# Expert-weight transfers regrouped in an audio-tower kernel: layer 1 in the early recurrent blocks, layer 2 in the output stage

**Profiler page.** How to read it: one execution, slowest core, us unless ns; L and a number is a source line. 1 busy time by engine, 2 the same in 40 slices (tenths; PEclk the granted TensorE clock), 3 DMA queues, 4 the chain that set the end, 5 groups by cost and what they waited for, 6 DMA issues and landing times.

```text
span 702.9 us, 14885 instructions
## 1 busy us (share of the span) xinstructions
PE 545.7 (78%) x4424; PEld 392.6 (56%) x4425; DVE 386.9 (55%) x1498; ACT 348.8 (50%) x1169; POOL 270.0 (38%) x274
## 2 busy tenths in 40 slices
PE   6958999983187879488763589861689999999992
PEld 5724555560043444244332367751588999999981
DVE  5871433440355577566776378969444555555540
ACT  3633443450355588576786467750144444444441
POOL 0030314420542234443643344504255556555642
PEclk9969898885578899988995697985799999999997
DMA  4390367985796300543567843232122332233223
GB/s 131 85 297 4 80 101 110 192 148 77 101 193 161 91 14 19 87 69 61 88 101 112 192 69 79 60 114 81 31 33 48 52 50 47 47 52 52 45 41 106
DMA packets 91019, 61.84 MB, mean 88 GB/s; under 512 B 41951, under 2 KB 86480, under 8 KB 90928
## 3 DMA queue, kind: packets, MB, share of 16 engines
q0 software_dynamic: 24512, 27.83, 25.3%
q1 hardware_dynamic: 66448, 33.31, 20.2%
HBM read 43.92 MB, written 15.60 MB: 85 GB/s over the span
## 4 chain that ended last, share of the span: by engine, by line
PE 32%; DVE 10%; DMA 9%; issue 4%; ACT 3%; SPq 2%; POOL 1%; POOLq 0%; DVEq 0%; ACTq 0%
PE bank L1076 10%; PE bank L1060 7%; PE bank L1065 4%; DMA acc_d<-arena,idx 3%; DMA arena<-Gst 3%; PE bank L866 2%; PE bank L936 2%; DMA arena<-arena 2%; PE bank L926 1%; PE bank L1051 1%; DVE arena L1690 1%; SPq L660 1%; DMA arena<-xn_d,idx 1%; DMA PRS<-in_L_attn_b_up 1%; PE bank L960 1%
## 5 line engine op out<-in xcount | busy, mean ns | idle before, releaser
L514 POOL TENSOR_TENSOR PRS<-M,MY 96x512 f32<-96x512 f32 (+1 forms) x56 | 61.7, 1166 | 94.5 <-DVE M L1499 85.3
L591 POOL DMA_INDIRECT acc_d<-arena,idx x39 | 62.7, 1608 | 80.9 <-DVE arena L1734 68.6
L1076 PE MATMUL bank<-arena 128*128 x468 | 85.4, 332 | 3.2 <-issue 1.8
L936 PE MATMUL bank<-PRS,ident 128*96 128x512 f32 (+1 forms) x112 | 67.2, 687 | 20.2 <-POOL PRS L514 19.2
L1076 PEld LDWEIGHTS bank<-arena 128*128 128x128 f32 x468 | 75.0, 190 | 7.8 <-issue 6.6
L1719 DVE TENSOR_TENSOR arena<-bank,b1c 128x384 f32<-128x384 f32 x78 | 39.8, 552 | 55.5 <-PE bank L1065 55.5
L926 PE MATMUL bank<-PRS,ident 128*96 128x384 f32 (+5 forms) x96 | 37.0, 473 | 34.4 <-DVE PRS L1479 34.4
L1060 PE MATMUL bank<-arena 128*128 128x128 f32 x468 | 60.0, 279 | 1.4 <-DVE arena L1719 0.9
L1060 PEld LDWEIGHTS bank<-arena 128*128 128x128 f32 x468 | 58.4, 195 | 2.0 <-DVE arena L1719 1.1
L1281 ACT ACTIVATE arena<-bank 128x256 f32<-128x256 f32 x39 | 15.0, 383 | 85.9 <-PE bank L1052 85.9
L866 PEld LDWEIGHTS bank<-arena 64*32 64x32 f32 (+6 forms) x1536 | 33.2, 117 | 35.4 <-issue 18.1
(11 more groups left out here) (317 smaller groups left out, 1283.6 us busy)
## 6 DMA issues: line engine op xcount, KB each, us to landing
arena<-in_L_ffn_w_slow SPq DMA_DIRECT2D x8, 576.0 KB, 5.4
arena<-in_L_ffn_w_fast POOLq DMA_DIRECT2D x8, 576.0 KB, 7.4
arena<-in_L_ffn_h_fast POOLq DMA_DIRECT2D x8, 576.0 KB, 7.0
arena<-in_L_ffn_w_slow SPq DMA_DIRECT2D x4, 768.0 KB, 8.8
arena<-in_L_ffn_w_fast POOLq DMA_DIRECT2D x4, 768.0 KB, 13.0
arena<-in_L_ffn_h_fast POOLq DMA_DIRECT2D x4, 768.0 KB, 8.3
arena<-in_L_ffn_w_slow SPq DMA_DIRECT2D x8, 192.0 KB, 9.2
hmix_d<-arena SPq DMA_DIRECT2D x1, 1536.0 KB, 16.3
```

The source lines that it names most:

```text
L514: eng.tensor_tensor(PR[t % 2][0:R, BLK - 2:BLK - 2 + n, :], M2[:, t % 2, :].unsqueeze(1).broadcast_to([R, n, HD]), MY[:, t % 2, BLK + firs ...
L591: eng.indirect_dma_start(out=acc_d, out_offset=IndirectOffsetOnAxis(ap=idx[:, s:s + 1], axis=0), in_=YO[s % 4], in_offset=None, compute_op ...
L936: mm = eng.matmul(bank[(J + 1) % 2][0:R, HD * first:], ident[:, 0:R], PR[t % 2][:, BLK - 2:2 * BLK - 2 - first, :], start=False, stop=Fals ...
L1076: mm = eng.matmul(bank[7][:, 0:D], HT2[:, P * c:P * (c + 1)], W2[:, ds(e * (KH * D) + D * c, D)], start=c == 0, stop=c == KH - 1)
```

**Starting point.**

| what | us |
|---|---|
| median of three runs | 711.91 |
| the profiled execution, its span | 704.61, 702.9 |
| recurrent steps, first to last square of U (line 1188) | 181.3 to 382.9 |
| tiles of the output stage on GpSimd, first start to last end | 394.59 to 453.29 |
| start of SyncE's spread for blocks 1 to 7 (each in step 5 of the block ahead) | 207.88, 232.98, 259.67, 281.18, 310.87, 336.18, 358.69 |
| DMA share in 185 to 205, 258 to 284, 284 to 320, 400 to 430, 430 to 472 | 0.95, 0.09, 0.54, 0.45, 0.21 |
| DMA rate in the same stretches, GB/s | 185, 20, 81, 85, 62 |
| GpSimd idle between the two h_fast2 transfers behind tile 5 | 6.31 |

**Reference program.**

```python
def step(carry, ins):                       # 64 steps, one after the other
    W, bb = carry
    q, k, v, e = ins
    Z = jnp.einsum('bhd,bhde->bhe', k, W) + bb[:, :, 0, :]
    g = _ln_l2_grad(Z, v - k, ttt_g, ttt_b)
    Wn = W - e4 * (k[..., :, None] * g[..., None, :])
    bn = bb - e4 * g[:, :, None, :]
    Zq = jnp.einsum('bhd,bhde->bhe', q, Wn) + bn[:, :, 0, :]
    return ((Wn, bn), q + _ln(Zq, ttt_g, ttt_b))
...
def body(acc, p):                           # over the 8 experts
    W1 = wf1 + mg1 * ws1 + hf1              # 192 x 768 each
    h = jnp.square(jnp.maximum(flat_x @ W1 + bb1, 0.0))
    W2 = wf2 + mg2 * ws2 + hf2              # 768 x 192 each
    y = h @ W2 + bb2
    return (acc + ge[:, None] * y, None)
```

**Modification.** Layer 1: the last three groups of adding transfers (h_fast1 of experts 4 and 5, w_fast1 and h_fast1 of experts 6 and 7) leave the start of the recurrence; each group's three parts are issued in steps 1, 2 and 3 of blocks 1, 2 and 3. Layer 2: the slow loads move from every second step of the first 16 to steps 1 and 2 of the first four blocks, and ScalarE waits for four of them at step 16 and for all eight at step 40. The sixteen adding transfers, of which fourteen were issued from step 30 to the end of the recurrence and two behind tile 5, are all issued between the tiles of the output stage: w_fast2 behind tiles 0 to 7, h_fast2 behind tiles 4 to 11, with a wait for the first four behind tile 4 and for the first twelve behind tile 8.

```diff
-            def add_w1(c, n):
+            def add_w1_part(c, n, part):
                 w = io["L0_ffn_" + n][2 * c:2 * c + 2]
-                if n == "w_fast1":
-                    eng.wait_ge(w_sc, 6 * (c + 1))
+                if part == 0:
+                    if n == "w_fast1":
+                        eng.wait_ge(w_sc, 6 * (c + 1))
+                    else:
+                        eng.wait_ge(w_acc, 16 * 3 * (2 * c + 1))
+                    eng.dma_start(w1[:, 2 * c:2 * c + 2, 0:HID], w[:, 0:P, :].rearrange("e p n -> p e n"), accum_op=ALU.add).then_inc(w_acc, 16)
                 else:
...
-            add_w1(2, "h_fast1")
-            add_w1(3, "w_fast1")
-
-            def add_w2(c, n, half):
-                e = 2 * c + half
-                eng.wait_ge(w_sc, 24 + 6 * (c + 1))
+            def add_w2(e, n):
+                eng.wait_ge(w_sc, 24 + 3 * (e + 1))
                 eng.dma_start(w2[:, e, :, :], io["L0_ffn_" + n][e].rearrange("(k p) d -> p k d", p=P), accum_op=ALU.add).then_inc(w_acc, 16)
...
-                if t == 3:
-                    add_w1(3, "h_fast1")
-                for c in range(3):
-                    for half in range(2):
-                        if t == 12 * c + 30 + half:
-                            add_w2(c, "w_fast2", half)
-                        if t == 12 * c + 36 + half:
-                            if half == 0:
-                                eng.wait_ge(w_acc, 16 * (24 + 4 * c + 2))
-                            add_w2(c, "h_fast2", half)
-            for half in range(2):
-                add_w2(3, "w_fast2", half)
+                if i in (1, 2, 3):
+                    if J == 1:
+                        add_w1_part(2, "h_fast1", i - 1)
+                    if J == 2:
+                        add_w1_part(3, "w_fast1", i - 1)
+                    if J == 3:
+                        add_w1_part(3, "h_fast1", i - 1)
...
             for i in range(NT):
                 y_tile(i)
-                if i == 5:
-                    eng.wait_ge(w_acc, 16 * 38)
-                    for half in range(2):
-                        add_w2(3, "h_fast2", half)
+                if i == 4:
+                    eng.wait_ge(w_acc, 16 * (24 + 4))
+                if i == E:
+                    eng.wait_ge(w_acc, 16 * (24 + E + 4))
+                if i < E:
+                    add_w2(i, "w_fast2")
+                if 4 <= i < E + 4:
+                    add_w2(i - 4, "h_fast2")
...
-                if t < 2 * E and t % 2 == 0:
-                    eng.dma_start(w2[:, t // 2, :, :], io["L0_ffn_w_slow2"][t // 2].rearrange("(k p) d -> p k d", p=P)).then_inc(w2_in, 16)
+                if t % BLK in (1, 2) and J < E // 2:
+                    e = 2 * J + t % BLK - 1
+                    eng.dma_start(w2[:, e, :, :], io["L0_ffn_w_slow2"][e].rearrange("(k p) d -> p k d", p=P)).then_inc(w2_in, 16)
...
                     if t == 16:
+                        eng.wait_ge(w2_in, 16 * 4)
+                    if t == 40:
                         eng.wait_ge(w2_in, 16 * E)
                     scale_w2((t - 16) // 2)
```

More of the change, by code:

```diff
@@ L458, in _, with add_w1 @@
             eng.wait_ge(gw_rep, 3)
-            def add_w1(c, n):
+            def add_w1_part(c, n, part):
                 w = io["L0_ffn_" + n][2 * c:2 * c + 2]
-                if n == "w_fast1":
-                    eng.wait_ge(w_sc, 6 * (c + 1))
-                else:
-                    eng.wait_ge(w_acc, 16 * 3 * (2 * c + 1))
-                eng.dma_start(w1[:, 2 * c:2 * c + 2, 0:HID], w[:, 0:P, :].rearrange("e p n -> p e n"), accum_op=ALU.add).then_inc(w_acc, 16)
-                for m in range(2):
+                if part == 0:
[4 more added lines that the diff above has]
+                    eng.dma_start(w1[:, 2 * c:2 * c + 2, 0:HID], w[:, 0:P, :].rearrange("e p n -> p e n"), accum_op=ALU.add).then_inc(w_acc, 16)
+                else:
+                    m = part - 1
                     eng.dma_start(w1[KB * m:KB * (m + 1), 2 * c:2 * c + 2, HID:WE],
                                   w[:, P:D, HH * m:HH * (m + 1)].rearrange("e p n -> p e n"), accum_op=ALU.add).then_inc(w_acc, 16)
+            def add_w1(c, n):
+                for part in range(3):
+                    add_w1_part(c, n, part)
             for i in range(NT):
```

**Predicted.** The prediction saw late small transfers lengthening the recurrence, and waits for transfers to land holding GpSimd's output-stage tiles. It summed 711.9 - 24 + 21 to about 709 us, range 694 to 722.

**Outcome.** Change in run time: -1.1%.

The changed kernel took 703.86 us (median of 20 runs) where the kernel before took 712.04 (median of 20 runs): a ratio of 0.9887, 95% interval 0.9858 to 0.9916. The ratio leaves out the slow runs, four of the 20 in the changed kernel. The time lies in the predicted range of 694 to 722 us; the value named was 709.

A forecast was written before the change was run, and what follows sets the result against it.

The forecast's parts named there:

- That a gain in the recurrence and a loss in the output stage nearly cancel: Whole kernel: about 24 us gained up to tile 0, about 21 us lost in the output stage; within 1% given 0.38.
- The recurrence is some 28 us too long, of which about 20 come free.: Recurrent steps, against about 22 us a block: 28 us too long, about 20 freed; three burst blocks keep 2 us each.
- A weight transfer costs time only where a small transfer lands late behind it.: Recurrent steps: background weight transfers cost only by delaying a gradient row or spread; eight steps took 29.7 us against 21.5.
- Four microseconds sooner at tile 0: Output stage's start: some 4 us sooner, as the last gradient rows no longer land behind two w_fast2 transfers.
- Tile 9 stands 58 us after tile 0 instead of 31.6, and is 26 us late: Output stage on GpSimd: tile 9 waits for twelve transfers at 4.5 us each, some 58 us after tile 0.
- The drained pipeline wins back some 5 us.: Output stage after tile 9: the drained pipeline may recover some 5 of 26 us, leaving a loss of about 21.

**Why the prediction came out right, and which of its steps did not.**

The main cause: the change is two changes of opposite sign. Its layer-1 and slow-load part, run alone, took 691.68 us against 711.23 for the kernel before on the same chip, 19.5 us less. Its layer-2 part, run alone, took 720.63, 9.4 us more. Together -10.1 us, and -8.2 was measured (703.86 against 712.04); with four runs of each part, the two differ by no more than the noise. The layer-2 part loses because GpSimd's tiles of the output stage stand in its queue behind waits for transfers to land: with the same sixteen transfers, but the second eight moved into the routing and so neither of the change's two waits ahead of a tile, the whole took 685.69 us. The time in which GpSimd stood still between the tiles, ahead of a transfer that it was to issue, fell from 28.0 to 3.7 us. In the kernel before it had been 6.3 us, so waits for landings make 21.7 of the 28.2 us that the tiles lost; the other 6.5 were not taken apart.

- **That a gain in the recurrence and a loss in the output stage nearly cancel** was right, and so was the range. The sum said -3 us and gave the largest chance, 0.38, to a change within 1%; -8.2 us was measured, a ratio of 0.9887. Both terms were too small: 24 us of gain were forecast and 32.6 measured (29.2 in the recurrence and 3.4 at its end), 21 us of loss were forecast and 28.2 measured. That the sum came within some 5 us is in part luck, as the two errors cancelled.
- **The recurrence is some 28 us too long, of which about 20 come free.** The 28 were right and the 20 were not: from step 0 to the last gradient row the time fell from 204.6 to 175.4 us, by 29.2. The first block gave back 11.8 us, the block with step 16 4.7, and all from step 24 on 12.0, near the 11, 4.5 and some 12.5 that were counted there. The mis-sized term is what was held back: 2 us each for three blocks that still get 2.3 MB of weights in a burst, an estimate from no row, and 2 us more with no reason given. These three blocks, between starts of the spread, took 20.5, 21.4 and 22.1 us, where eight steps with no weight transfer had taken 21.5 in the kernel before. Twelve gradient rows did land late behind the bursts, after 4.9 to 10.1 us, but early enough in their block for what needs them.
- **A weight transfer costs time only where a small transfer lands late behind it.** This step failed in the first block, in which six transfers also cost by being issued. There GpSimd issued six layer-1 transfers back to back, from 184.85 to 191.3 us, and its product of the step stood behind them; TensorE waited up to 5.9 us for it, beside 4.2 us for a spread that landed late. The block took 34.6 us before and 22.8 with one transfer per step in the next blocks; moving the slow loads alone left it at 34.5. In a later block of the kernel before the step holds: a gradient row issued at 288.35 behind two layer-2 transfers, in the last step of its block, landed after 8.36 us, where the median is 2.8, and TensorE waited up to 6.7 us for it. The Trainium skill ("DMA: Bandwidth & Descriptors", section "Issuing engines are not separate DMA queues") says that transfers started by any engine run on the same 16 DMA engines and interleave, and that the time to issue one is usually small relative to the transfer. The late gradient row agrees with the first. The second holds for one transfer here (1.45 us to issue one of layer 2, 7.0 to land), but six in a row in front of a product counted.
- **Four microseconds sooner at tile 0**: 3.4 measured (8.7 to 5.3 us from the last gradient row's issue).
- **Tile 9 stands 58 us after tile 0 instead of 31.6, and is 26 us late**: it stood 58.6 us after it, 26.9 late. The wait that the prediction named, for twelve transfers behind tile 8, was the longest one, 11.3 us. But the path to the 58 was partly luck. The twelfth transfer landed 57.4 us after tile 0, though not at the 4.5 us each that were estimated from no row: the sixth to the twelfth landed 3.7 us apart on average. The fifth and the sixth came 6.9 us behind the one ahead of them, each issued only after it had landed. For the fifth that was the change's own wait behind tile 4 (4.1 us of GpSimd's time), for the sixth a wait in the queue that the prediction had not seen (5.4 us).
- **The drained pipeline wins back some 5 us.** This step failed. From the start of tile 9 to the end of tile 15 it took 28.5 us, against 27.1 before. The sixteenth transfer waited 7.2 us in the queue behind tile 11 until the fifteenth had landed; without these the stretch would be 21.3 us, so a win of the forecast size fits the numbers, but the wait ate it. The stage lost 28.2 us, not 21.

What stays open: why it is the sixth and the sixteenth transfer that are held until the one ahead has landed, and why this pair of profiled executions shows 2.8 us of the 8.2. The execution of before was faster than all 20 timed runs, and 2.6 us of the difference lie between the last tile and the expert loop (55.4 us, where two kernels with the same output stage took 58.0).

**What to carry to other kernels.**

A transfer in the background can be paid for in the queue of the engine that issues it: one at a time, in steps in which that engine would be idle, it was free here; six in a row held a product on the critical path, and a wait for a transfer to land held every tile behind it. It can also be paid for in a small transfer that lands late behind it, but only where that one is needed soon: rows that landed up to 10.1 us after their issue cost nothing early in a block, and one with 8.36 us at a block's end held TensorE. Put a wait for a landing where the engine has nothing urgent behind it (here in the routing: 685.7 us against 703.9), and try the parts of a change alone, as the better half was hidden: 691.7 us without the other.

**What the runs showed of the hardware that was not expected.**

The sixth and the sixteenth layer-2 adding transfer wait in GpSimd's queue, in the output stage with no semaphore in the profile that ends the wait. In every trace they are issued only once the transfer ahead of them has landed (us from the start of the execution; a landing is the start of the issue plus the time to landing):

| kernel | fifth landed | sixth issued | fifteenth landed | sixteenth issued |
|---|---|---|---|---|
| before | 333.74 | 334.00 | 416.76 | 417.53 |
| changed | 388.77 | 389.04 | 434.15 | 434.92 |
| layer-1 and slow-load part alone | 314.12 | 314.38 | 396.97 | 397.74 |
| layer-2 part alone | 406.57 | 406.83 | 451.46 | 452.24 |
| slow loads alone | 333.69 | 333.95 | 415.99 | 416.76 |
| second eight behind the last tile | 390.58 | 390.85 | 463.61 | 464.38 |
| second eight in the routing | 385.19 | 385.46 | 461.31 | 468.44 |

The sixth comes 0.26 or 0.27 us behind that landing in all seven, the sixteenth 0.77 or 0.78 us in six. In the last row the sixteenth was issued when the fifteenth had landed 7.1 us before, and GpSimd did not stand still for it. The place in the queue decides, and not the expert or the stage. The sixteenth waits longer the more transfers are still under way: 6.31 us in the kernel before (two transfers behind tile 5), 7.16 in the changed one, 23.20 with seven issued just ahead of it. What makes these two places differ from the others no run shows.

TensorE's granted clock followed the tiles. Windows of the changed kernel and then of the kernel before (us; busy time and instructions of PE, PEld, DVE, ACT, POOL; granted clock; DMA share; GB/s):

```profile
406.00:418.00 12.00, 5.21 (x30) 4.54 (x31) 4.72 (x20) 2.58 (x16) 0.66 (x2) 0.57 1.10 171
418.00:447.00 29.00, 22.34 (x127) 19.22 (x128) 16.92 (x72) 14.54 (x85) 17.36 (x25) 0.71 0.77 131
```

```profile
428.00:453.00 25.00, 22.91 (x167) 19.54 (x166) 21.21 (x90) 18.22 (x107) 10.51 (x19) 0.91 0.20 58
```

While tile 9 was held the clock stood near its lower level (0.57 of the full 2.4 GHz; the lower one is 1.2), and it was still 0.71 on average over the last seven tiles, where the kernel before had 0.91 in its steady part. A pair of 128x192 multiplications that took 0.49 us in the kernel before then took 0.87 (kernel before, then changed):

```profile
449.44 0.49 PE L985 MATMUL bank<-PRS,arena 128*128 128x192 f32 x2
...
447.33 0.87 PE L987 MATMUL bank<-PRS,arena 128*128 128x192 f32 x2
```

The Trainium skill ("TensorE: Matmul & The Clock Gate", section "What's actually happening") says that the throttled state is the default and that activity releases it; the windows above agree. What this cost could not be told from the runs: the stretch behind the last tile took 58.9 us, and 58.0 in two kernels whose tiles were not held.
